# Causal attention stage: order of the score units, and who spreads V

**Trace summary.** The page is one execution under the profiler, slowest core; times in us unless marked ns, Lnnn a source line. Parts: engine busy times, 40 slices in busy tenths (PEclk is TensorE's granted clock), DMA queues, the critical chain, the costliest instruction groups (busy, mean ns, idle before and its releaser), DMA issues.

```text
span 645.6 us, 19858 instructions
## 1 busy us (share of the span) xinstructions
PE 510.4 (79%) x8000; PEld 348.6 (54%) x8000; DVE 445.4 (69%) x870; ACT 427.9 (66%) x1202; POOL 211.3 (33%) x242
## 2 busy tenths in 40 slices
PE   3969875888988788851489997688899888999862
PEld 3947664676776577641322224455665555565541
DVE  6688995121121389977857887589988999988980
ACT  3569982334234589942457777788888888888850
POOL 5237700000000277916700000323444335454323
PEclk9989996799999989996579998799999999999987
DMA  9411120033232122000064520000000000000000
GB/s 280 127 55 53 54 84 3 0 107 121 75 101 72 40 55 55 11 1 1 1 136 92 110 54 1 2 3 2 12 10 9 16 8 8 8 8 15 12 10 24
DMA packets 27467, 29.64 MB, mean 46 GB/s; under 512 B 4881, under 2 KB 19218, under 8 KB 27410
## 3 DMA queue, kind: packets, MB, share of 16 engines
q1 hardware_dynamic: 25362, 24.64, 14.3%
q0 software_dynamic: 2048, 4.20, 2.3%
HBM read 12.84 MB, written 9.70 MB: 35 GB/s over the span
## 4 chain that ended last, share of the span: by engine, by line
PE 54%; DVE 23%; ACT 10%; issue 9%; POOL 2%; DMA 1%; DVEq 0%; ACTq 0%; POOLq 0%
PE ps L800 11%; PE ps L869 7%; PE ps L777 7%; PE ps L893 4%; DVE BIG L1333 4%; PE ps L861 4%; DVE MX L1322 4%; PE ps L698 3%; ACT BIG L1102 3%; DVE BIG L1288 2%; PE ps L706 2%; DVE MX L1273 2%; PE ps L651 2%; PE ps L903 2%; PE ps L907 2%
## 5 line engine op out<-in xcount | busy, mean ns | idle before, releaser
L1322 DVE TENSOR_REDUCE MX<-ps 128x4 f32<-128x768 f32 (+7 forms) x128 | 92.1, 740 | 31.3 <-PE ps L783 31.3
L1042 ACT ACTIVATE PRS<-ps,MX 128x128 f32<-128x128 f32 (+5 forms) x384 | 102.2, 398 | 11.9 <-DVE MX L1322 11.1
L777 PE MATMUL ps<-kz,qy 64*128 64x320 f32 (+7 forms) x512 | 87.6, 450 | 8.7 <-ACT XNS L1042 4.8
L515 POOL DMA_INDIRECT BIG<-y_rows,SLOT x32 | 30.3, 946 | 147.3 <-DMA y_rows<-GATES 137.8
L548 POOL TENSOR_TENSOR kz<-qkT,cf 128x512 f32<-128x512 f32 x16 | 16.6, 1039 | 168.5 <-ACT qkT L1031 168.5
L1102 ACT ACTIVATE BIG<-ps,b 128x336 f32<-128x336 f32 x64 | 33.2, 540 | 56.8 <-PE ps L861 54.9
L1389 DVE TENSOR_TENSOR GATES<-ps,b 112x384 f32<-112x384 f32 x16 | 8.9, 558 | 83.8 <-PE ps L869 83.8
L800 PE MATMUL ps<-BIG,Vbd 128*32 128x256 f32 (+7 forms) x1024 | 55.5, 295 | 9.0 <-DVE BIG L1333 8.1
L1042 ACT ACTIVATE XNS<-ps,MX 128x224 f32<-128x224 f32 (+1 forms) x128 | 48.5, 463 | 21.0 <-DVE MX L1322 21.0
L777 PEld LDWEIGHTS ps<-kz,qy 64*128 64x128 f32 x512 | 41.2, 189 | 29.8 <-issue 20.4
L1333 DVE STREAM_TRANSPOSE BIG<-PRS 128x768 f32<-128x768 f32 (+2 forms) x96 | 57.1, 621 | 0.0
(11 more groups left out here) (159 smaller groups left out, 1140.8 us busy)
## 6 DMA issues: line engine op xcount, KB each, us to landing
BIG<-BIG SPq DMA_DIRECT2D x48, 128.0 KB, 2.3
BIG<-in_L_ffn_W_dram SPq DMA_DIRECT2D x16, 256.0 KB, 3.7
xin_rows<-zeros SPq DMA_DIRECT2D x1, 2688.0 KB
BIG<-xin_rows SPq DMA_DIRECT2D x8, 336.0 KB, 4.8
y_rows<-GATES SPq DMA_DIRECT2D x8, 336.0 KB, 2.9
X<-in_L_attn_x_dram SPq DMA_DIRECT2D x4, 512.0 KB, 6.1
out_dram<-OB SPq DMA_DIRECT2D x16, 128.0 KB, 1.8
b<-in_L_ffn_b_dram SPq DMA_DIRECT2D x1, 512.0 KB, 4.8
```

The lines of the kernel that those rows point to most:

```text
L515: pool.indirect_dma_start(G[:, t, :], None, y_rows, bass.IndirectOffsetOnAxis(SLOT[:, t:t + 1], 0)).then_inc(gathered[c], 16)
L777: pe.matmul(both, q, kz[r:r + 64, par, :, 0:kn], start=(at == 0), stop=False, skip_group_check=True, tile_position=(r, 0))
L1042: last = act.activation(PR1[slot][:, to:to + kn], PS[slot][:, i, src:src + kn], ACT.Exp, bias=MX1[:, slot, j, i, g:g + 1])
L1322: a = dve.tensor_reduce(MX1[:, slot, j, :, :], PS[slot][:, :, at:at + 2 * kn].rearrange("p i (g k) -> p i g k", g=2), AX.X, ALU.max, negat ...
```

**Old kernel.**

| | before |
|---|---|
| time, median of 3 (lowest to highest) | 652.04 us (650.26 to 652.96) |
| time of the profiled execution | 647.44 us |
| its span in the profile | 645.6 us |
| mean granted TensorE clock | 0.927 |
| PE busy | 510.4 us (79%) |
| DVE busy | 445.4 us (69%) |
| ACT busy | 427.9 us (66%) |
| POOL busy | 211.3 us (33%) |

**Computes.**

```python
def _L1_attn_ref(x, Wq, Wk, Wv, Wo, bo, denom_bias):     # x: (16, 256, 128), 16 heads of 8
    q = split_heads(x @ Wq.T)
    k = split_heads(x @ Wk.T)
    v = split_heads(x @ Wv.T)
    sim = jnp.einsum('bhid,bhjd->bhij', q, k) / math.sqrt(hd)
    causal_mask = jnp.triu(jnp.ones((n, n), dtype=bool), k=1)
    sim = jnp.where(causal_mask, neg, sim)
    sim_max = jnp.max(sim, axis=-1, keepdims=True)
    exp_sim = jnp.exp(sim - sim_max)
    denom = jnp.sum(exp_sim, axis=-1, keepdims=True) + jnp.exp(denom_bias)
    attn = exp_sim / denom
    out = jnp.einsum('bhij,bhjd->bhid', attn, v)
    out = out.transpose(0, 2, 1, 3).reshape(b, n, d)
    return out @ Wo.T + bo
...
x = x + s * g      # s: this attention, g: gate of the block
```

**Modification.** The units are taken in another order. ACT copies Q and K of the next sequence ahead of the first exponentials. ACT copies V out of PSUM in one piece, and Pool makes the block-diagonal form from that copy with a mask. The exponentiated bias of the denominator is added by ACT while it copies the sums out of PSUM, in a second instruction, and no longer by DVE; DVE's division is in three parts in place of four and sits at other units. Pool finishes sequence n-3 ahead of scaling n-2. In the diff, `VS` is a part of `TH` that this stage does not use otherwise.

```diff
--- before.py
+++ after.py
...
@@ -113,7 +113,7 @@
 class Causal:
 
 
-    UNITS = ((5,), (3, 0), (6,), (2, 1), (4,), (7,))
+    UNITS = ((3, 0), (2, 1), (7,), (6,), (5,), (4,))
     U = len(UNITS)
     SLOTS = 3
     LAG = 2
...
@@ -249,7 +250,7 @@
         w_qkv1 = sb("w_qkv1", [P, 3 * D])
         w_out1 = sb("w_out1", [P, D])
         bo = sb("bo", [P, D])
-        ebias = sb("ebias", [P, HG])
+        ebias = sb("ebias", [P, 1])
         ident4 = sb("ident4", [P, P], BF16)
 
         cn_w1 = sb("cn_w1", [P, 128])
@@ -287,6 +288,7 @@
         LG = OB[:, 0, :, :].rearrange("p a (t e) -> p (a t) e", e=EXPERTS)
         RA, RB = (TH[:, 0, 2 * i:2 * i + 2, :].rearrange("p a (t e) -> p (a t) e", e=EXPERTS) for i in (0, 1))
         OH = SG[:, 0, 0:2, :].rearrange("p a (e t) -> p (a e) t", t=TILES)
+        VS = TH[:, :, 2:4, :].rearrange("p a t d -> p a (t d)")
         OHB = sb("OHB", [P, EXPERTS, TILES], BF16)
         CN, CS = (SG[:, i, 2:4, :].rearrange("p a c -> p (a c)") for i in (0, 1))
         R1 = sb("R1", [P, TILES])
...
@@ -425,7 +426,8 @@
                 (gc_w[0][:, :], d["L1_ffn_gc_w1"]), (gc_w[1][:, :], d["L1_ffn_gc_w2"]), (gc_w[2][:, :], d["L1_ffn_gc_w3"]),
                 (gc_b[0][:, :], col(d["L1_ffn_gc_b1"])), (gc_b[1][:, :], col(d["L1_ffn_gc_b2"])),
                 (gc_b[2][:, :], everywhere(d["L1_ffn_gc_b3"])), (arange[:, :], everywhere(d["L1_ffn_adaptive_range"])),
-            ] + [(ebias[32 * h:32 * h + 32, :], bias[h:h + 1, :].broadcast_to([32, HG])) for h in range(HG)]
+                (ebias[:, :], col(d["bias_rows"])),
+            ]
             assert len(second) == N_SECOND
             for dst, src in second:
                 sp.dma_start(dst, src).then_inc(second_in, 16)
@@ -552,6 +554,16 @@
                     qkT[:, par, 0:S].rearrange("p (j q) -> p j q", q=QB).unsqueeze(2).broadcast_to([P, JB, HG, QB]),
                     const["qmask4"].unsqueeze(1).unsqueeze(3).broadcast_to([P, JB, HG, QB]), ALU.mult).then_inc(A.q_ready, 1)
 
+            def expand(n, par):
+
+                pool.wait_ge(A.v_taken, n + 1)
+                after(pool, A.pv_made, n - 1)
+                pool.tensor_tensor(
+                    Vbd[:, par, :, :].rearrange("p k (g h d) -> p (k g) h d", h=HG, d=HD),
+                    VS[:, par, :].rearrange("p (k d) -> p k d", d=HD).unsqueeze(2).broadcast_to([P, JB * HG, HG, HD]),
+                    const["onesbd"][:, 0:32:HD].unsqueeze(1).unsqueeze(3).broadcast_to([P, JB * HG, HG, HD]), ALU.mult
+                ).then_inc(A.v_ready, 1)
+
             def scale(n, par):
 
                 pool.wait_ge(A.inverses_made, n + 1)
@@ -580,14 +592,17 @@
                     for p in (0, 1):
                         pool.wait_ge(ffn[p]["gate"], CHUNKS // 2)
                     widen(n, par)
+                    expand(n, par)
                 if left:
                     widen(n + 1, 1 - par)
                 if left == 2:
                     stage(n + 2, par)
+                if age == 3:
+                    finish(n - 3, 1 - par)
                 if age >= 2:
                     scale(n - 2, par)
-                if age == 3:
-                    finish(n - 3, 1 - par)
+                if left:
+                    expand(n + 1, 1 - par)
                 if not left:
                     scale(n - 1, 1 - par)
                     finish(n - 2, par)
@@ -746,7 +761,7 @@
                 def qk(n, par):
 
                     pe.wait_ge(A.x_staged, n + 1)
-                    after(pe, A.v_ready, n)
+                    after(pe, A.v_taken, n)
                     for i in (0, 1):
                         last = pe.matmul(psX[:, i * S:(i + 1) * S], w_qkv1[:, i * D:(i + 1) * D], xT[:, par, :],
                                          start=True, stop=True)
@@ -1043,21 +1058,18 @@
                                                       bias=MX1[:, slot, j, i, g:g + 1])
                     last.then_inc(A.probs_made, 1)
 
-                def spread(n, par):
+                def take_v(n, par):
 
                     act.wait_ge(A.v_made, n + 1)
-                    after(act, A.pv_made, n - 1)
-                    for h in range(HG):
-                        dst = Vbd[32 * h:32 * h + 32, par, :, :].rearrange("p k (g h d) -> p (k g) h d", h=HG, d=HD)
-                        src = psX[32 * h:32 * h + 32, 0:S].rearrange("p (k d) -> p k d", d=HD)
-                        v = act.activation(dst[:, :, h, :], src, ACT.Copy)
-                    v.then_inc(A.v_ready, 1)
+                    after(act, A.v_ready, n - 1)
+                    act.activation(VS[:, par, :], psX[:, 0:S], ACT.Copy).then_inc(A.v_taken, 1)
 
                 def keep_sums(n, par):
 
                     act.wait_ge(A.pv_made, n + 1)
                     after(act, A.o_ready, n - 1)
-                    act.activation(OS[:, par, :], psO[:, :], ACT.Copy).then_inc(A.sums_kept, 1)
+                    act.activation(OS[:, par, 0:S], psO[:, 0:S], ACT.Copy)
+                    act.activation(OS[:, par, S:2 * S], psO[:, S:2 * S], ACT.Identity, bias=ebias[:, 0:1]).then_inc(A.sums_kept, 1)
 
                 def keep_out(n, par):
 
@@ -1069,15 +1081,15 @@
                 def step(n, par, age, left):
                     if age == 0:
                         take_qk(n, par)
-                        spread(n, par)
+                        take_v(n, par)
                     for u in range(A.U):
-                        probs(n, par, u)
                         if u == 0 and left:
                             take_qk(n + 1, 1 - par)
+                        probs(n, par, u)
                         if u == 2 and age == 3:
                             keep_out(n - 3, 1 - par)
                         if u == 4 and left:
-                            spread(n + 1, 1 - par)
+                            take_v(n + 1, 1 - par)
                         if u == 5 and age:
                             keep_sums(n - 1, 1 - par)
                     if not left:
@@ -1086,6 +1098,7 @@
                         keep_out(n - 1, 1 - par)
                         keep_out(n, par)
 
+                act.wait_ge(bias_made, 1)
                 each_late(act, step)
 
             act.wait_ge(vbd_zeroed, 1)
@@ -1336,19 +1349,15 @@
 
                 def invert(n, par, part):
 
-                    done = 3 * n + part
+                    done = 2 * n + part
                     if part == 0:
                         dve.wait_ge(A.sums_kept, n + 1)
                         dve.transpose(DT[:, :], OS[:, par, S:2 * S]).then_inc(A.divided, 1)
                     if part == 1:
                         den = DT[:, :].rearrange("p (j h d) -> p j h d", j=JB, d=HD)[:, :, :, 0]
                         dve.wait_ge(A.divided, done)
-                        dve.tensor_tensor(RC[:, :, :], den, ebias[:, :].unsqueeze(1).broadcast_to([P, JB, HG]), ALU.add
-                                          ).then_inc(A.divided, 1)
+                        dve.reciprocal(RC[:, :, :], den).then_inc(A.divided, 1)
                     if part == 2:
-                        dve.wait_ge(A.divided, done)
-                        dve.reciprocal(RC[:, :, :], RC[:, :, :]).then_inc(A.divided, 1)
-                    if part == 3:
                         dve.wait_ge(A.divided, done)
                         after(dve, A.o_ready, n - 1)
                         dve.transpose(RD[:, par, :], RC[:, :, :].rearrange("p j h -> p (j h)").unsqueeze(2)
@@ -1361,14 +1370,14 @@
                             turn(n, par, u - A.LAG)
                         elif age:
                             turn(n - 1, 1 - par, A.U - A.LAG + u)
-                        if u < 4 and age >= 2:
-                            invert(n - 2, par, u)
+                        if u in (2, 3, 4) and age >= 2:
+                            invert(n - 2, par, u - 2)
                     if not left:
                         for u in range(A.U - A.LAG, A.U):
                             turn(n, par, u)
-                        for part in range(4):
+                        for part in range(3):
                             invert(n - 1, 1 - par, part)
-                        for part in range(4):
+                        for part in range(3):
                             invert(n, par, part)
 
                 each_late(dve, step)
...
@@ -1489,7 +1497,7 @@
     w2 = np.ascontiguousarray(inputs["L0_ffn_W2"]).reshape(EXPERTS * FC, P, D)
     a["L0_ffn_W2"] = np.ascontiguousarray(w2.transpose(1, 0, 2))
 
-    a["bias_by_head"] = np.ascontiguousarray(np.ascontiguousarray(inputs["L1_attn_denom_bias"]).reshape(HG, HG))
+    a["bias_rows"] = np.repeat(np.ascontiguousarray(inputs["L1_attn_denom_bias"]).reshape(HEADS), HD)
     a["consts"] = constants()
     return a
 
...
```

More of the change, by code:

```diff
@@ L51 @@
 BANKS = 4
-N_SECOND = 26
+N_SECOND = 23
 C2 = EROWS // 2
@@ L128, in __init__ @@
         self.q_ready = sem(f"{name}_q_ready")
+        self.v_taken = sem(f"{name}_v_taken")
         self.v_ready = sem(f"{name}_v_ready")
@@ L414, in _ @@
```

(2 more changed lines are left out.)

**After the run.** The kernel now needs 2.7% less time.

| | before | after |
|---|---|---|
| time, median | 651.15 us (646.0 to 652.96) | 633.35 us (630.83 to 633.76) |
| ratio, 95% interval | | 0.9732 (0.9696 to 0.9768): faster |
| time and span of the profiled execution | 647.44, 645.6 us | 633.12, 631.3 us |
| first matmul of the causal stage starts at | 400.14 us | 399.52 us |
| stage, from there to the end of the span | 245.46 us | 231.78 us |

The account below looks back on a forecast made before the run. No engine was full; hand-overs as well as DVE and PE set the period, with PE's 12.0 us a sequence as bound. 652.0 - 10.5 (sequences) - 1.3 (last unit) = 640.2 us, predicted as 640 us, range 632 to 648.

Parts of the forecast that it names:

- The term of the sequence: Last (causal) stage: 12.9 us a sequence, 0.7 less than about 13.6, which over 15 sequences is 10.5 us.
- Most of the 1.2 us should go: PE's output projection waits 1.2 us a sequence behind ACT's Q and K copy; moving the copy earlier removes most.
- The V copies taken off ACT: ACT loses four V copies of 374 ns, gains one of 256 columns and a second sums copy: about 0.9 us net.
- DVE loses the bias addition: DVE no longer adds the denominator's bias: 471 ns in the profile row, perhaps 0.3 us of busy time.
- Pool's new product stays off the path: Pool gains a 1,024-column product of 1.9 us, reaching 8 of 13 us; values need it only a sequence later.
- The new order lays the large units beside the values and the small ones where PE had waited: Large score units go beside PE's value matmuls, small ones where DVE and ACT kept PE waiting; no separate size given.
- The last unit's 1.3 us: Last unit shrinks from 1,024 to 640 columns, saving 1.3 us in transpose (three eighths of 1163 ns), maximum and exponentials.
- The way to a slower kernel: Three large units on three score buffers hold up PE 0.3 us more a sequence: about 657 us; slower chance 0.06.

**Why the prediction was right in sign, short in size, and wrong in its main reason.**

The main cause of the outcome: in the steady part of the causal stage one sequence takes 12.78 in place of 13.67 us, because less of DVE's work stands between PE's V projection of one sequence and PE's value matmuls of the next. That loop has a half on PE (values, scores of three units, V projection), which took 7.66 to 7.71 us in the kernels before and after and in the five variants whose chain of waits runs through it, and a half on DVE (maxima and transposes of three units), which fell from 6.0 us (with ACT's copy of Q and K alone moved) to 5.1 us. Three edits together gave the whole gain in the period: ACT's Q and K copy ahead of the first exponentials, the new order of the units, and DVE's division kept out of DVE's half. With these three alone, V spread by ACT and the bias added by DVE as before, the kernel took 633.43 us and 12.78 us a sequence. The order is needed: the whole change with the old order took 13.34 us a sequence. So is the place of the division: with the order and the Q and K copy alone it was 13.24 us, and DVE then had no room left, being counted as busy for 119.72 of 120 us. That the Q and K copy is needed is less well shown: with the order alone PE still waited 1.2 us a sequence for it and the period was 13.43 us, but the whole change with only this copy back at its old place was not run.

Point by point:

- The time forecast was 640 us, 11.8 us less than a base of 652.0 us, from 0.7 us a sequence over 15 sequences and 1.3 us at the end; measured were 633.35 us, 17.8 us less than the 651.15 us of the kernel before. In the profiled pair the stage became 13.7 us shorter, 1.9 us more than forecast. The term of the sequence was too small: 0.89 us in the steady part, where 0.7 us was expected, or 12.6 us between the sums of the first and the sixteenth sequence for 10.5 us forecast. It had been put between the old period and PE's busy time of 12.0 us without following the loop. The filling of the pipeline gave 1.0 us more, for which there was no term. The rest of the distance to 633.35 us is mostly the base: the profiled execution of the kernel before took 647.44 us, 4.6 us under it, and the start of the stage alone varied by 4.4 us over the traces. No trace of the stage accounts for the 3.5 us by which the medians differ more than the profiled pair.
- "Most of the 1.2 us should go" by moving the Q and K copy: this step failed. The wait went from its place, but with the copy alone moved the kernel took 647.57 against 648.8 us, and the period did not change. PE waited 1.3 us a sequence for DVE's last transpose instead. A wait on one engine is worth its length only if what comes next on the loop is already there, and here it was not: in the kernel before, the projection that had waited for the copy ended at 505.63 us and DVE's last transpose at 505.70 us, and the values needed both.
- The V copies taken off ACT, about 0.9 us of work a sequence net: the amount is about right, and its worth in the steady part is nil (12.78 us with and without). In the traces it shortens the filling of the pipeline, for which the prediction had no term: by 0.9 us up to the first sums when V alone is changed, and by 2.0 us when it is added to the rest. Of these 2.0 us, 0.9 us is PE's shorter wait for V, and the rest came while the granted clock of PE was at 0.5 for 3.4 us in the trace without it. The medians of the kernels with and without it, 633.35 and 633.63 us, don't confirm 2.0 us.
- DVE loses the bias addition, 471 ns in the profile, perhaps 0.3 us of work: mis-read. Those 471 ns held mostly standing still, for the addition takes 0.17 us beside an idle Pool. And that it leaves DVE was not what counted: left on DVE but moved to another unit, it gave the same 12.78 us. In the schedule with the new order and the Q and K copy it lasted 1.66 us in each sequence of the steady part. Moving the division two units later, where the addition found Pool idle and took 0.17 us, brought the period only from 13.24 to 13.10 us; with the last part of the division, 0.40 us, out of DVE's half as well it was 12.78 us.
- Pool's new product stays off the path: right. It takes 2.13 us, not 1.9, and Pool has room: 25.88 of 40 us busy. The period is the same without it.
- The new order lays the large units beside the values and the small ones where PE had waited: right, and the largest share that was measured, 0.56 us of 0.89 when it is taken away from the whole.
- The last unit's 1.3 us: too large. From the end of the last scores to the last value matmuls it took 4.26 us before and 3.60 us after, 0.66 us less. Part of the reason is that the two units ahead of the last one are larger in the new order: their transposes, which come first, took 1.95 us in place of 1.62 us. Also, the 1,163 ns that stood for the transpose of 1,024 columns is a mean over 1,024 and 896 columns; over 1,024 it took 1.23 us, and over 640 it took 0.80 us.
- The way to a slower kernel, three large units in a row holding PE up on the three score buffers by 0.3 us more: it did not come. That wait fell from 4.2 to 0.8 us in 160 us, and PE does the values of the sequence before between the scores of the large units.

**What to carry to other kernels.**

In a software pipeline in which no engine is full, look for the loop: follow the chain of waits over one period, note which part of each engine's work stands in it, and move work out of that part before taking work away. A wait that is removed gives nothing where a second chain is equally late, so compare the period, and not the wait, before and after. A share of busy time near 100% isn't proof of work: compare the duration of one instruction with that of the same instruction at a place where its neighbours are idle.

**What the runs showed of the hardware.**

DVE's addition of 128x32 reads two operands from SBUF and stood still while a product on Pool ran. It took 0.17 to 0.21 us beside an idle Pool, 0.49 us (median) in the kernel before, 1.11 us with the Q and K copy alone moved, and 1.66 us with the order as well. In the last two it ended within 0.05 us of Pool's product for Q, and in the kernel before within 0.05 us of Pool's product for K, each time one that had begun before the addition did. DVE's transposes were not held up: that of 640 columns took 0.82 us beside Pool's product and 0.82 us with Pool idle. The profile counts the standing still as busy time of DVE: 119.72 of 120 us with the addition at 1.66 us, and 109.07 us with it at 0.17 us. The Trainium skill, page "SBUF — State Buffer", section "🔬 SBUF: two separate sides", says that a port pair is shared by the two engines under an exclusive lock, which a DVE instruction with two SBUF inputs and a Pool instruction that reads SBUF hold against each other for their whole length. The trace agrees: the addition ended at 502.63 us and Pool's product at 502.59 us.
